# ScalarE's seeds and negation ahead of the turn, chosen rows kept for the patch, and an eighth place for expert weights

## Chip, cores and metric

One NeuronCore of a Trainium2 chip runs the kernel. The metric is device time in microseconds; the median of three runs before the change is 2925.41 (2921.63 to 2929.51). PE is TensorE's matmul, PEld its weight load, DVE is VectorE, ACT ScalarE, POOL GpSimd, SP SyncE.

## What is computed

The input `x` has 16 images of 128 channels and 128 x 128 places, all in fp32. The reference, cut to what matters:

```python
def _L0_conv_ref(x, w):                       # per image, n = 16384 places
    gram = jnp.einsum('bcn,bdn->bcd', xf, xf) / N
    y = jnp.einsum('bcd,bdn->bcn', gram, xf)
    return jnp.einsum('oc,bchw->bohw', w, y.reshape(B, C, H, W))

def _L0_ffn_ref(x, gate_w, gate_b, weight1, weight2):   # E=64 experts, K=8, H=512, O=128
    logits = jnp.einsum('bsd,ed->bse', x, gate_w) + gate_b
    probs = jax.nn.softmax(logits, axis=1)              # over the places
    vals, idx = jax.lax.top_k(probs.transpose(0, 2, 1), K)
    ...
    pooled = jnp.einsum('bked,bke->bed', gathered, topv)
    h = gelu(einsum('ebd,edh->ebh', [pooled, 1], weight1))
    out = einsum('ebh,eho->ebo', [h, 1], weight2)
    weighted = jnp.einsum('beo,bke->bkeo', out, topv)
    return zeros.at[batch, flat_idx].add(weighted)

x = x + _L0_conv_ref(_ln_c(x), conv_w)                  # norm over the channels
t = _to_tokens(x)
t = t + _L0_ffn_ref(_ln_t(t), gate_w, gate_b, weight1, weight2)
x = _from_tokens(t, x)
```

So each image needs its Gram matrix before its own update; each expert takes the 8 places with the largest softmax values; their normalized rows are pooled, run through the expert, and added back to the 512 chosen places of an image.

## The kernel before

An image is cut into 16 chunks (`NG`) of 1024 places, 256 chunks in all (`NCH`). One step `t` of the main loop works on several chunks at once, each at its own stage, on five engines with a hand-written order each; semaphores tie them together, and each engine runs its list strictly in that order.

- **TensorE** (loop in `tensor`): `conv(t)` multiplies chunk t by the image's matrix `BT`; `logits(t-3)`; `x2_back(t-2, h)` turns the two halves of the normalized tokens; `xT_tiles(t+19, h)` turns the two halves of a new chunk; `gram_tiles(t+16)` adds to the Gram matrix. When t is a multiple of 16 (a border) the image changes: `matrix` makes the next `BT` from the finished Gram matrix, and conv comes late in the step.
- **ScalarE** (loop in `scalar`): `copy_x2(t-2, h)` L495 and `copy_xT(t+19, h)` L489 empty the turned halves; `norm_z` L511 normalizes chunks t+16 (second half) and t+17 (first half) for the Gram product; `seed(t-1)` L501 and L503 is the first guess of the inverse root of the variances; `softmax_part(t-3)` L520 is the exponential with its sum. Before, the seed stands in the middle of the step, behind a copy of each kind, and the softmax at its end.
- **POOL** (loop in `gpsimd`): `variance(t-1)` L366 to L373, then it waits for the seed, `root(t-1)` L386 to L391, `scale_x2(t-1, h)` L398, and `negate_max(t-3)` L377 between the halves, on which the exponential waits. One step in two it issues an indirect gather L410 of 128 chosen rows (`G`) of an earlier image, and it weights them L423 (`weigh`).
- **VectorE** (loop in `vector`): `tokens(t, h)` L638 adds conv's result to the tokens, `stats_x2` L645 and `stats_x` L630 are statistics, `best(t-3)` L660 and L662 finds the 8 largest logits of the chunk with their places (the search). At a border best and stats_x come first. In steps 2 to 10 of a block it also chooses an image's rows (`choose_top` to `choose_weights`; `pick` L694 in four steps, two a step) and takes the statistics of the gathered rows L750.
- **SP** issues the loads of x (19 to 21 chunks ahead), the stores of tokens to `tok_scratch`, and the expert weights. `pool_rows` L924 and L925 on TensorE sums the weighted rows per expert into the bank that also holds the Gram matrix; `copy_pooled` L525 on ScalarE takes it out.

Of the expert weights, 16 groups (`NQ`) of 4 experts, each two loads of 1024 KB, `NS` = 7 have a place before the expert stage, where `load_w` L265 and L266 follows for a group when an earlier one is done with (`down_done`). Then, image by image, `patch` multiplies the expert rows by a selection matrix; `patch_add` adds the chosen token rows, which POOL fetches a second time (`gather_patch` L450); `scatter_patch` L458 writes them back to `tok_scratch`; SP loads the image's tokens, TensorE turns them L1029, ScalarE and VectorE copy them, and ScalarE's queue stores them to the output. The order of the change's surroundings on ScalarE before:

```python
if has_after(a): copy_x2(a, 0)
...
if u < NCH: copy_xT(u, 0)
if NG <= t + GRAM < NCH: norm_z(t + GRAM, 1, (0, 1))
if has_chain(t - 1): seed(t - 1)
if NG <= t + GRAM < NCH: norm_z(t + GRAM, 1, (2, 3))
if has_after(a): copy_x2(a, 1)
if u < NCH: copy_xT(u, 1)
if 0 <= t + GRAM + 1 < NCH: norm_z(t + GRAM + 1, 0, (0, 1, 2, 3))
if has_after(t - 3): softmax_part(t - 3)
```

## Time and profile before

| | |
|---|---|
| median of three runs | 2925.41 us |
| profiled execution: time, span | 2922.07, 2920.3 us |
| busy: PE, DVE, ACT, POOL | 2208.6, 2227.4, 1588.0, 1796.1 us |
| mean granted TensorE clock | 0.906 |
| moved by DMA | 606.00 MB, mean 208 GB/s |

The profile is of one execution. Busy time counts what an engine executes, without semaphores and the issue of transfers; the granted clock is the share of 2.4 GHz that the throttle let through. A wait is put down to the work whose end released it. Times in rows count from the start of the span. The shares are means over stages with different limits: a main loop to about 1910, its tail to 2093, the expert stage, and the output stage from 2197.

### The profile page before, as it was taken

The page shows a single profiled execution, that of the slowest core. Times are in us where ns is not written, and L with a number is a line of the kernel's source. Part 1 is how long each engine was busy: PE and PEld are TensorE (multiplying, and loading weights), DVE is VectorE, ACT ScalarE, POOL GpSimd, SP SyncE. Part 2 cuts the span into 40 slices and gives each one's busy share as a digit, 9 for nine tenths or more (in the row PEclk, how much of TensorE's full clock was granted, in tenths as well). Part 3 has the DMA queues.
Part 4 walks back from the last instruction along what each step waited for, and adds up shares of the span by engine and source line. Part 5 has one row for each costly group of instructions (what it writes and reads, how often), then busy time and mean ns, then how long its engine had stood idle before and what let it go on. Part 6 is the DMA issues. An engine that isn't in the chain of part 4 may idle for free.

```text
span 2920.3 us, 57475 instructions
## 1 busy us (share of the span) xinstructions
PE 2208.6 (76%) x16934; PEld 1859.2 (64%) x16934; DVE 2227.4 (76%) x8402; ACT 1588.0 (54%) x4456; POOL 1796.1 (62%) x5628
## 2 busy tenths in 40 slices
PE   7989899989899898998989989866443445544445
PEld 6777777777777777777777777754233344544445
DVE  6889999999999999999999999976443445534432
ACT  6777777777777777777777777732211121211212
POOL 5666777777777777777777777787603443324410
PEclk9999999999999999999999999997776776767767
DMA  4444444444444444444444444343559999999999
GB/s 153 147 142 136 148 133 152 139 144 143 141 143 142 143 143 145 141 140 144 143 141 147 138 144 142 133 149 120 195 200 372 390 396 384 407 393 383 407 388 413
DMA packets 211529, 606.00 MB, mean 208 GB/s; under 512 B 20240, under 2 KB 22608, under 8 KB 178320
## 3 DMA queue, kind: packets, MB, share of 16 engines
q1 hardware_dynamic: 181520, 442.90, 43.0%
q10 hardware_dynamic: 17408, 134.22, 11.3%
q0 software_dynamic: 12288, 25.19, 2.6%
q8 instruction: 137, 2.24, 0.3%
q14 instruction: 176, 1.44, 0.2%
HBM read 324.31 MB, written 277.94 MB: 206 GB/s over the span
## 4 chain that ended last, share of the span: by engine, by line
POOL 24%; PE 22%; DMA 20%; ACT 19%; issue 10%; DVE 3%; SPq 2%; POOLq 0%; ACTq 0%; DVEq 0%
POOL z L398 12%; PE bank L916 9%; DMA Y<-row_scratch 8%; ACT bank L520 6%; PE bank L886 5%; DMA out_dram<-Y 5%; ACT zT L511 5%; ACT Y L489 5%; PE bank L878 2%; DMA tok_scratch<-G,RU_all 2%; POOL wk L387 2%; POOL pr L391 2%; ACT p L503 2%; POOL wk L386 2%; DMA tok_scratch<-zT,RU_all 2%
## 5 line engine op out<-in xcount | busy, mean ns | idle before, releaser
L398 POOL TENSOR_SCALAR z<-Y,pr 128x128 f32<-128x128 f32 x2048 | 733.3, 375 | 26.6 <-POOL pr L391 0.4
L511 ACT ACTIVATE zT<-Y,pr 128x128 f32<-128x128 f32 x1984 | 653.4, 393 | 13.5 <-POOL pr L391 13.3
L908 PE MATMUL bank<-zT 128*128 128x128 f32 x4096 | 560.8, 282 | 121.7 <-ACT zT L511 121.7
L638 DVE SCALAR_TENSOR_TENSOR Y<-bank,pr,Y 128x128 f32<-128x128 f32 x2048 | 571.0, 341 | 50.8 <-PE bank L878 40.3
L908 PEld LDWEIGHTS bank<-zT 128*128 128x128 f32 x4096 | 494.4, 192 | 168.4 <-ACT zT L511 168.4
L495 ACT ACTIVATE x2c<-bank 128x512 f32<-128x512 f32 x512 | 299.8, 586 | 482.6 <-PE bank L886 482.6
L1029 PE MATMUL bank<-ident,X 128*128 128x128 f32 x2048 | 297.6, 316 | 348.5 <-DVE Y L859 130.2
L1029 PEld LDWEIGHTS bank<-ident,X 128*128 128x128 f32 x2048 | 280.7, 166 | 365.4 <-DVE Y L859 133.4
L878 PE MATMUL bank<-BT,X 128*128 128x128 f32 x4096 | 505.5, 278 | 1.1 <-DVE Y L638 1.1
L878 PEld LDWEIGHTS bank<-BT,X 128*128 128x128 f32 x4096 | 484.4, 195 | 1.7 <-DVE Y L638 1.5
L597 ACT ACTIVATE Y<-bank 128x512 f32<-128x512 f32 x256 | 143.2, 599 | 608.7 <-PE bank L1029 390.9
L645 DVE BATCH_NORM_STATS2 st<-Y 128x6 f32<-128x128 f32 x2048 | 442.6, 279 | 9.3
L630 DVE BATCH_NORM_STATS2 st<-Y 128x6 f32<-128x128 f32 x2048 | 416.2, 276 | 4.2 <-ACT Y L489 4.2
L916 PE MATMUL bank<-x2c,gwT 128*64 128x512 f32 x1024 | 284.6, 628 | 118.7 <-ACT bank L520 117.8
L886 PEld LDWEIGHTS bank<-ident,z 128*128 128x128 f32 x2048 | 234.1, 144 | 214.4 <-POOL z L398 186.6
L859 DVE COPY Y<-bank 128x512 f32<-128x512 f32 x256 | 165.9, 687 | 212.6 <-PE bank L1029 103.0
L886 PE MATMUL bank<-ident,z 128*128 128x128 f32 x2048 | 327.6, 286 | 0.0
L894 PE MATMUL bank<-ident,X 128*128 128x128 f32 x2048 | 306.2, 274 | 2.4 <-ACT Y L489 1.3
L489 ACT ACTIVATE Y<-bank 128x512 f32<-128x512 f32 x512 | 300.2, 586 | 11.8 <-PE bank L894 10.0
L386 POOL TENSOR_TENSOR wk<-p 128x16 f32<-128x16 f32 (+1 forms) x275 | 59.2, 215 | 304.5 <-ACT p L503 304.5
L894 PEld LDWEIGHTS bank<-ident,X 128*128 128x128 f32 x2048 | 240.8, 142 | 3.8 <-ACT Y L489 1.7
L660 DVE MAX8 cand<-bank 128x8 f32<-128x512 f32 x256 | 176.5, 690 | 83.6 <-PE bank L916 83.5
(134 smaller groups left out, 2363.9 us busy)
## 6 DMA issues: line engine op xcount, KB each, us to landing
X<-in_x_dram SPq DMA_DIRECT2D x256, 512.0 KB, 4.1
tok_scratch<-Y SPq DMA_DIRECT2D x256, 512.0 KB, 3.2
X<-tok_scratch SPq DMA_DIRECT2D x64, 2048.0 KB, 17.9
out_dram<-Y ACTq DMA_DIRECT2D x64, 2048.0 KB
X<-in_L_ffn_weight_dram SPq DMA_DIRECT2D x24, 1024.0 KB, 11.6
Y<-in_L_ffn_weight_dram SPq DMA_DIRECT2D x8, 1024.0 KB, 11.5
Y<-row_scratch SPq DMA_DIRECT2D x32, 128.0 KB, 28.7
G<-tok_scratch,RU_all POOLq DMA_INDIRECT x176, 3.7
```

Of the source, the lines that this page charges most:

```text
L398: ins = pool.tensor_scalar(z2[:, (2 * a + h) % 3, i % 4, :], Y[:, a % RY, i, :], pr[:, a % RP, 8 + i:9 + i], 1.0, ALU.mult, ALU.mult)
L489: act.activation(Y[:, u % RY, 4 * h:4 * h + 4, :].rearrange("p t c -> p (t c)"), XT[h][:, :], ACT.Copy).then_inc(xT_copied, 1)
L511: ins = act.activation(zT[:, w % 2, 4 * h + i, :], Y[:, w % RY, 4 * h + i, :], ACT.Copy, scale=pr[:, t % RP, 4 * h + i:4 * h + i + 1])
L630: ins = dve.bn_stats(st[:, t % 2, i, :], Y[:, u % RY, i, :])
L638: ins = dve.scalar_tensor_tensor(tile, bank[h][:, (i % 4) * 128:(i % 4 + 1) * 128], pr[:, (a - 18) % RP, i:i + 1], tile, ALU.mult, ALU.add)
L645: ins = dve.bn_stats(st[:, a % 2, 8 + i, :], Y[:, a % RY, i, :])
L878: ins = pe.matmul(bank[h][:, i * 128:(i + 1) * 128], X[:, a % RX, h, i * 128:(i + 1) * 128], BT[:, :], start=True, stop=True)
L886: ins = pe.transpose(TC[h][:, i * 128:(i + 1) * 128], z2[:, (2 * a + h) % 3, i, :], ident[:, :])
L894: ins = pe.transpose(XT[h][:, i * 128:(i + 1) * 128], X[:, u % RX, h, i * 128:(i + 1) * 128], ident[:, :])
L908: ins = pe.matmul(GM[:, 0:128], z, z, start=(v % NG == 0 and i == 0), stop=(v % NG == NG - 1 and i == 7))
L916: ins = pe.matmul(LG[h * E:(h + 1) * E, :], gwT[:, :], x2c[:, h, :], start=True, stop=True)
L1029: ins = pe.transpose(bank[m % TB][:, i * 128:(i + 1) * 128], xin[n % NW][:, q // 4, (q % 4) * 4 + i, :], ident[:, :])
```

## The change

On ScalarE, except at a border, the second half's four normalizations and the seed move to the front of the step, ahead of the copies; the softmax moves ahead of the first half's normalizations, and makes the negated maximum itself, where POOL made it before. The pooling products move from the end of step 15 of a block into the border step, behind conv and ahead of the second `xT_tiles` half; the gathers, the rows' statistics and the weights come one step later. SP stores each image's gathered rows, before they are weighted, to `kept_scratch`, and loads them from there for the patch in place of POOL's second gather; POOL's weighting waits for the store. The normalized tokens' buffers `zT`, `z2` and `x2c` become one, `F`, whose first 4096 columns are an eighth place for expert weights once the last logits are done. The third patch buffer moves into `Y`. The diff, with the lines that only name a semaphore left out:

```diff
-FETCH = 32
-TAKEN = 40
-TURN = 47
-LATE_FETCH = {B - 3: NCH - NG, B - 2: NCH - 7}
+FETCH = 33
+TAKEN = 41
+TURN = 48
+LATE_FETCH = {B - 3: NCH - NG + 1, B - 2: NCH - 7}
...
-NS = 7
+NS = 8
...
+    kept = nc.dram_tensor("kept_scratch", (B, 128, K * C), f32, kind="Internal").ap()
...
-        zT = sb("zT", [128, 2, 8, 128])
-        z2 = sb("z2", [128, 3, 4, 128])
-        x2c = sb("x2c", [128, 2, 512])
+        F = sb("F", [128, 4608])
+        zT = F[:, 0:2048].rearrange("p (s t c) -> p s t c", s=2, t=8)
+        z2 = F[:, 2048:3584].rearrange("p (s t c) -> p s t c", s=3, t=4)
+        x2c = F[:, 3584:4608].rearrange("p (h n) -> p h n", h=2)
...
-        Wf = [Xf[:, s * 4096:(s + 1) * 4096] for s in (1, 2, 3, 4, 0)] + [Yf[:, s * 4096:(s + 1) * 4096] for s in range(NS - NW)]
+        Wf = [Xf[:, s * 4096:(s + 1) * 4096] for s in (1, 2, 3, 4, 0)] + [Yf[:, s * 4096:(s + 1) * 4096] for s in range(2)]
+        Wf.append(F[:, 0:4096])
...
-        G2 = [G, Yf[:, YE + 10624:YE + 11648].rearrange("p (k c) -> p k c", k=K), zT[:, 0, :, :]]
+        G2 = [G, Yf[:, YE + 10624:YE + 11648].rearrange("p (k c) -> p k c", k=K), Yf[:, YE + 12160:YE + 13184].rearrange("p (k c) -> p k c", k=K)]
...
+            def keep_rows(b):
...
+                if b < B - 1:
+                    sp.wait_ge(gathered, 128 * (b + 1))
+                else:
+                    for q in range(K // 2):
+                        sp.wait_ge(last_gathered[q], 32)
+                sp.dma_start(kept[b], G[:, :, :].rearrange("p k c -> p (k c)")).then_inc(rows_kept, 16)
...
             for t in range(0, LAST + 1):
...
+                for b in range(B):
+                    if t == taken_at(b) and b < B - 1:
+                        keep_rows(b)
...
+                if g == NS - 1:
+                    sp.wait_ge(logit_done, NCH)
...
+            keep_rows(B - 1)
...
             def load_rb(b):
...
+            def load_kept(b):
...
+                if b >= 3:
+                    sp.wait_ge(scattered[b % 3], 128 * (b // 3))
+                sp.dma_start(G2[b % 3].rearrange("p k c -> p (k c)"), kept[b]).then_inc(g_loaded[b % 3], 16)
...
+            sp.wait_ge(rows_kept, 16 * B)
...
+            sp.wait_ge(pool_rows_done, B)
+            for b in range(3):
+                load_kept(b)
...
+                    load_kept(b + 3)
...
         @block.gpsimd
         def _(pool):
...
-            def negate_max(a):
-                pool.wait_ge(max_ready, a + 1)
-                pool.tensor_scalar(negm[:, a % 2:a % 2 + 1], cand[:, (a // NG) % 2, a % NG, 0:1], -1.0, 1.0,
-                                   ALU.mult, ALU.mult).then_inc(negm_ready, 1)
...
             def root(t):
...
             def weigh(b, part):
...
+                pool.wait_ge(rows_kept, 16 * (b + 1))
...
-                if has_after(t - 3):
-                    negate_max(t - 3)
...
-            def gather_patch(b, k):
-                if b >= 3:
-                    pool.wait_ge(scattered[b % 3], 128 * (b // 3))
-                pool.indirect_dma_start(out=G2[b % 3][:, k, :], out_offset=None, in_=tok_rows[b][:, :],
-                                        in_offset=bass.IndirectOffsetOnAxis(ap=RU_all[:, b, k:k + 1], axis=0)
-                                        ).then_inc(g_loaded[b % 3], 16)
...
             def scatter_patch(b, k):
...
-            pool.wait_ge(pool_rows_done, B)
-            for s in range(RY):
-                pool.wait_ge(tok_stored[s], 16 * ((NCH - 1 - s) // RY + 1))
-            for b in range(3):
-                for k in range(K):
-                    gather_patch(b, k)
...
-                    if 3 <= w + 1 < B:
-                        gather_patch(w + 1, 2 * k)
-                        gather_patch(w + 1, 2 * k + 1)
...
         @block.scalar
         def _(act):
...
             def softmax_part(a):
...
+                act.wait_ge(max_ready, a + 1)
+                act.activation(negm[:, a % 2:a % 2 + 1], cand[:, (a // NG) % 2, a % NG, 0:1], ACT.Copy, scale=-1.0
+                               ).then_inc(negm_ready, 1)
...
             for t in range(FIRST, LAST + 1):
...
+                border = has_after(t) and t % NG == 0
+                if not border and NG <= t + GRAM < NCH:
+                    norm_z(t + GRAM, 1, (0, 1, 2, 3))
+                if not border and has_chain(t - 1):
+                    seed(t - 1)
...
-                if has_after(t) and t % NG == 0:
+                if border:
...
-                if NG <= t + GRAM < NCH:
-                    norm_z(t + GRAM, 1, (0, 1))
-                if has_chain(t - 1):
+                if border and has_chain(t - 1):
...
-                if NG <= t + GRAM < NCH:
-                    norm_z(t + GRAM, 1, (2, 3))
+                if border and NG <= t + GRAM < NCH:
+                    norm_z(t + GRAM, 1, (0, 1, 2, 3))
...
+                for b in range(B):
+                    if t == turned_at(b):
+                        copy_pooled(b)
...
+                if has_after(t - 3):
+                    softmax_part(t - 3)
...
-                if has_after(t - 3):
-                    softmax_part(t - 3)
...
-                    if at(t, TURN) is not None:
-                        act.wait_ge(pool_rows_done, at(t, TURN) + 1)
...
-                for b in range(B):
-                    if t == turned_at(b):
-                        copy_pooled(b)
...
             def patch_add(b):
...
-                dve.wait_ge(g_loaded[b % 3], 128 * (b // 3 + 1))
+                dve.wait_ge(g_loaded[b % 3], 16 * (b // 3 + 1))
...
+                    pe.wait_ge(pooled_ready, pos0(v // NG - 3))
...
             def matrix(i):
...
-                pe.wait_ge(pooled_ready, pos0(i - 2))
...
-                if u < NCH:
-                    xT_tiles(u, 1)
...
+                for b in range(B):
+                    if t == turned_at(b):
+                        pool_rows(b)
+                if u < NCH:
+                    xT_tiles(u, 1)
...
-                for b in range(B):
-                    if t == turned_at(b):
-                        pool_rows(b)
```

## Rows read from the trace of the kernel before

**Rows 1.** By stretches: length, busy us of PE, PEld, DVE, ACT, POOL; clock, DMA, GB/s

```profile
439.36:1789.63 1350.27, 1222.19 (x9396) 1020.55 (x9395) 1279.08 (x5314) 978.10 (x2884) 1027.68 (x3554) 1.00 0.43 143
...
787.22:794.76 7.54, 6.81 (x54) 5.65 (x54) 6.71 (x27) 5.47 (x16) 5.04 (x20) 1.00 0.44 141
...
807.67:811.55 3.88, 3.88 (x37) 3.88 (x36) 3.81 (x17) 3.25 (x10) 3.53 (x13) 1.00 0.42 102
...
1910.52:2093.00 182.48, 102.35 (x582) 73.10 (x584) 109.19 (x432) 46.88 (x119) 127.29 (x390) 0.76 0.39 130
...
2093.00:2151.00 58.00, 35.58 (x469) 20.13 (x462) 33.06 (x63) 17.85 (x22) 18.79 (x18) 0.80 1.03 362
...
2197.00:2920.00 723.00, 341.51 (x2464) 320.30 (x2464) 300.37 (x501) 143.22 (x256) 222.07 (x220) 0.71 0.98 397
```

**Rows 2.** Chain of waits in a body step: start us, us, what

```profile
692.47 0.22 ACT p L503
...
693.98 1.42 POOL z L398 x4
...
695.59 0.79 ACT bank L520 x2
...
696.51 1.08 PE bank L916 x4
...
698.70 0.59 ACT Y L489
```

**Rows 3.** Waits of VectorE in 75 to 1911: us in total, times, longest us

```profile
DVE cand L660 <- PE bank L916: 46.6, 15, 4.0
...
DVE Y L638 <- PE bank L878: 34.2, 60, 3.1
```

**Rows 4.** Timeline, POOL, one gather step: start us, us, engine, operation

```profile
705.68 0.25 POOL L366 TENSOR_TENSOR wk<-st 128x16 f32<-128x16 f32 x1
...
713.22 0.25 POOL L366 TENSOR_TENSOR wk<-st 128x16 f32<-128x16 f32 x1
```

**Rows 5.** Timeline at the border of chunk 96, TensorE and VectorE

```profile
801.11 1.90 PE L924 MATMUL bank<-fold,G 128*128 128x64 f32 x16
...
804.52 0.70 DVE L660 MAX8 cand<-bank 128x8 f32<-128x512 f32 x1 [2.99 <-PE bank L916]
...
806.57 1.95 PE L878 MATMUL bank<-BT,X 128*128 128x128 f32 x16
...
807.67 1.12 DVE L638 SCALAR_TENSOR_TENSOR Y<-bank,pr,Y 128x128 f32<-128x128 f32 x4
...
810.14 1.95 PE L878 MATMUL bank<-BT,X 128*128 128x128 f32 x16
```

**Rows 6.** By stretches, two borders without pooling products, columns as in rows 1

```profile
180.72:194.97 14.25, 11.49 (x77) 8.56 (x76) 9.72 (x39) 9.01 (x29) 7.84 (x31) 0.88 0.23 75
...
303.92:316.81 12.89, 10.13 (x77) 7.99 (x77) 9.72 (x38) 9.00 (x29) 7.84 (x31) 1.00 0.23 84
```

**Rows 7.** Timeline of the tail, POOL and VectorE

```profile
1921.08 0.18 POOL L377 TENSOR_SCALAR negm<-cand 128x1 f32<-128x1 f32 x1
...
1992.65 0.95 POOL L410 DMA_INDIRECT G<-tok_scratch,RU_all  x1 [6.63 <-issue]
...
2072.86 0.49 DVE L750 BATCH_NORM_STATS2 st<-G 128x6 f32<-128x128 f32 x2 [0.93 <-DMA G<-tok_scratch,RU_all]
...
2077.50 2.54 POOL L423 TENSOR_SCALAR G<-G,rw 128x128 f32<-128x128 f32 x6
```

**Rows 8.** DMA queue in 2093 to 2151 (MB, share); the page's DMA issues

```profile
q0 software_dynamic: 608, 1.25, 6.1%
...
tok_scratch<-Y SPq DMA_DIRECT2D x256, 512.0 KB, 3.2
```

**Rows 9.** Timeline, POOL beside a pick

```profile
732.12 1.70 POOL L398 TENSOR_SCALAR z<-Y,pr 128x128 f32<-128x128 f32 x4
...
733.22 0.35 DVE L694 SCALAR_TENSOR_TENSOR junk<-iota,posf,rtab 128x128 f32<-128x128 f32 x1
```

More of the change, by code:

```diff
@@ L169, in build @@
         rows_stored = sem("rows_stored")
+        rows_kept = sem("rows_kept")
         gathered = sem("gathered")
```

## Prediction

> **What bounds the kernel now.** I read the time by stage first: of 2920.3 us of span, the loop over the 256 chunks takes from 75 to about 1910, a tail without new input to 2093, the expert stage some 85 from there, and the output stage from 2197 to the end. The view by stretches gives each stage its limit [rows 1]. In the body (439 to 1790, eleven blocks of 16 chunks in 1350.3) VectorE is busy 1279.1, 95%; TensorE runs at full granted clock. In 2093 to 2151 the DMA engines are full (1.03) at 362 GB/s, and from 2197 on again (0.98) at 397 GB/s. An ordinary step with no choosing in it lasts 7.54, and VectorE works 6.71 of it.
>
> Who sets the 7.54 stands in the chain of waits [rows 2]: ScalarE's copies, its seed at 692.47, POOL's root and scaling (693.98), POOL's negation, the exponential at 695.59, TensorE's logits at 696.51, the turn, and ScalarE's copy of the next step at 698.70. It is a ring: the seed stands behind the copies on ScalarE, so root, scaling, negation and the next exponential wait for the turn, which waits for the logits, which wait for the exponential. In choosing steps VectorE is the longer one. So what a reordering can win in the loop is what VectorE waits for TensorE: 46.6 at the search for the best (15 times, up to 4.0) and 34.2 at the token update, together 80.8 [rows 3]. The rest of its idle time is the gap between instructions and stays.
>
> **ScalarE's reordering.** With four normalizations and the seed first, then the four copies, then the softmax, no engine goes round that ring any more. What is late next? TensorE is busy at most 6.81 in an ordinary step, ScalarE 5.47 and the negation, POOL its own turn, VectorE 6.71 and about 0.07 of gaps: VectorE, at 6.8 [rows 1]. The rings that remain are shorter. From the end of VectorE's search the exponential and its read take 0.79, the logits 1.08 [rows 2], with releases about 2.2; VectorE asks for those logits only a step less the search's own 1.4 later, 5.4. About 3 us are free, and a late POOL is felt by VectorE only beyond them. POOL in a step with a gather goes from its first instruction at 705.68 to the next at 713.22, 7.54 with the negation in it [rows 4]; without its 0.18 [rows 7] 7.36, against 1279.1 / 176 = 7.27 busy and some 0.1 of gaps that VectorE needs in the mean step of a block, and 8 of 16 steps gather: level at worst. So I take all the 80.8 but 4 us at the two ends, where the first chunk's own start (a wait of 3.1) and POOL's turns at the end hold: **76.8 gained**, if nothing new comes in. Two things do, both at the block's border.
>
> **The pooling products at the border.** Sixteen matmuls for the pooled rows (1.90) and two more stand today between the last Gram product and the logits [rows 5], on the way to the search. They move behind the border's conv. VectorE's wait of 2.99 ahead of the border's search is counted above as gained; by my estimate conv can start 1.6 after VectorE's last step ends (logits at -1.3, first half turned by 0.2, matrix and copy by 1.35, two more turns), and VectorE has 3.1 of its own until it needs it. But the next chunk's conv now stands behind conv, pooling products, half a turn and the Gram products, which also wait for the pooled copy. Today the two convs start 3.57 apart (806.57 and 810.14) [rows 5], 32 matmuls at 0.112, while VectorE needs 3.88 for the step between [rows 1]. With 18 matmuls of products and 4 of half a turn more, 2.0 and 0.45, and 0.05 for the copy they start about 6.05 apart, at 7.65; VectorE is ready at 7.0 and gets its first bank 1.1 later than conv starts, as at 806.57 to 807.67: at 8.75. That is a new stall of **1.8**, at the 12 borders of chunks 48 to 224 that carry these products and a Gram product behind them: 21.6 given back. Bounds: 0 (the conv is that much earlier) and 2.4 (the pooled copy waits in ScalarE's queue longer), 0 to 29.
>
> **The granted clock at the border.** Without the products TensorE idles from its last Gram product to the logits, by my estimate 1.8. The trace has two borders without them and otherwise alike: one lasted 14.25 at a mean granted clock of 0.88, the other 12.89 at 1.00 [rows 6]. So a fall to half clock, 1.2 GHz, costs 1.36, and came once in two. For 14 borders I take half, 14 x 0.68 = 9.5 given back; bounds 0 and 19. Loop: 76.8 - 21.6 - 9.5 = **45.7**.
>
> **Negation on ScalarE.** 256 instructions leave POOL and come to ScalarE. A narrow one costs ScalarE 0.22 [rows 2], and its 5.47 of 7.54 [rows 1] hides it; uncovered, 256 x 0.22 = 56. In the body POOL had room. In the tail POOL is the bound, with two gathers in a step, and the negation takes 0.18 of its turn [rows 7]: 17 steps x 0.18 = **3.1**, bounds 0 and 4.
>
> **Kept rows.** Sixteen stores of 512 KB go into SP's queue, with a wait for the gather; behind it stand loads 19 chunks ahead and token stores, DMA is 43% busy, so nothing. POOL's weighting now waits for the store, two steps after the last gather was issued: 15 us for landing and store together, covered. For the last image the weighting starts at 2077.50 [rows 7]; the last gather has landed by 2072.9, when its statistics start, and a store of 512 KB, as the tokens', lands after 3.2 [rows 8], so about 1 us of cover. If a transfer ahead is still running, all of it comes out one for one: 0 to 8. I take 0. The one-step shift of gather, statistics and weighting changes no count.
>
> **The softmax of chunk 254** now stands behind the pooled copy in the tail, which costs up to 2, and its predecessors no longer wait for POOL, which gains as much: 0, bounds -2 to 2. POOL also stood 6.63 between two gathers there with nothing to wait for in the profile [rows 7]; instructions shift, so this may vanish or come twice: -7 to 7.
>
> **The eighth place.** A group's weights are two loads of 1024 KB. Nine groups are loaded in the full stretch now, eight after: 2.10 MB at 362 GB/s = 5.8. The third new preload is issued after the last logits, in time ahead of the last gathers. Patch gathers of the first three images move 1.25 MB in the same stretch on POOL's queue, 6.1% of 58 us or 3.5 [rows 8]; as plain loads they are issued before the first weight load, when the engines are idle. Expert stage: **9.3**, bounds 4 and 11.
>
> **Patch rows in the output stage.** 104 gathers of 64 KB, 6.8 MB, become 13 loads. At the gathers' rate above, 1.25 MB in 3.5 us or 353 GB/s, they take 19.3; at the stage's 397 [rows 1] 17.1: **2.2**. That POOL issues 128 fewer is worth nothing where DMA is full. Bounds 0 and 5.
>
> **Sum:** 45.7 + 3.1 + 9.3 + 2.2 = 60.3. The profiled execution took 2922.07, so 2862; it lies 3.3 under the median of 2925.41, so I predict **2865**.
>
> **Rivals.** (a) *POOL held by the picks.* Four scalings take 1.70 beside a pick (0.35 each, two in a step) and 1.42 otherwise [rows 2, 9]. In the new order picks meet the gathers' issue. If each pair costs POOL 0.7 there, a gather step takes 8.1 against VectorE's 6.71 + 0.70 + 0.1 = 7.5, and four pick steps leave POOL 2.4 behind. Were the 3 us of room not there, this costs up to 2.4 in 12 blocks: **2893**. For it: POOL's turn is near VectorE's. Against: the step with the gathered rows' statistics, right behind, is longer for VectorE and lets POOL catch up. [...]
>
> (b) *No stall at the border* and full clock there, because the Gram product overlaps better than I think: 31 less, **2834**.
>
> (c) *The change does not reach the steps*: the ring closes through the seed instead of through the copies, steps stay at 7.5, and only tail, expert and output stage gain 14.6: **2911**. For it: ScalarE now stands at the seed until POOL's variance is done, with four copies behind it. Against: the 3 us above.
>
> (d) *Slower: half clock in ordinary steps.* If the small waits ahead of the logits let TensorE's clock fall as in the tail (0.76 granted in 1910 to 2093, against 1.00 in the body [rows 1]), its 6.81 become 9.0 against 7.67 now, 240 x 1.3 more: about **3220**. It decides once over a quarter of the time is at half clock. Against: the body has such waits now and ran at 1.00.
>
> **How the numbers follow.** Forecast 0.66, (a) 0.10, (b) 0.09, (c) 0.10, (d) 0.05. 0.3%, 8.8 us, is about what a measurement can tell from no change. (c) lies at that edge and gives half to each side: faster 0.66 + 0.10 + 0.09 + 0.05 = 0.90, same 0.05, slower 0.05. The range 2832 to 2897 holds forecast, (a) and (b), 0.85, less the forecast's own ends.
>
> **What would show it.** Ordinary steps of 6.8 where they were 7.54; VectorE's waits for TensorE in the loop near 30 instead of 80.8, now ahead of the second chunk of a block; logits at a border at 1.08 or, at half clock, 1.97; POOL waiting for the seed 0.6 a step; the full stretch of weight loads some 9 shorter; the output stage within 3 of 723. Wrong would be: blocks still near 122.7, TensorE's clock below 0.95 in the body, or POOL standing at the kept rows.

## The result, and the profile after

The changed kernel takes **2832.26 us** (median of 4 runs, 2831.06 to 2835.37) against 2926.15 for the kernel before beside it: a ratio of 0.9682, 95% interval 0.9665 to 0.9698. 2865 was forecast, and the range began at 2832. So the direction was right and the gain half as large again as forecast: 93.9 instead of 60. The median lies 0.3 inside the lower end of the range, so that it lies inside at all is luck.

The profiled execution took 2833.31, its span is 2831.5. From the two traces, in the order of time (the loop runs from VectorE's first token update of chunk 0 to that of chunk 240, the tail to the first expert product, the expert stage to the first scatter, the output stage from the first block's load to the end):

| | before | after | change | forecast |
|---|---|---|---|---|
| loop | 1835.4 | 1772.7 | -62.7 | -45.7 |
| tail | 175.5 | 173.4 | -2.1 | -3.1 |
| expert stage | 91.1 | 85.0 | -6.1 | -9.3 |
| output stage | 723.1 | 705.5 | -17.6 | -2.2 |
| the rest of the span | 95.2 | 94.9 | -0.3 | 0 |

The stages add up to 88.8 of the 93.9; the rest is that the profiled execution before was 4.1 under its median and the one after 1.1 above.

By stretches of the changed kernel, columns as in [rows 1]: two borders without pooling products, the body, the step of chunk 94, the first step of chunk 96's block, the stretch of weight loads, the output stage.

```profile
169.73:180.73 11.00, 9.08 (x62) 7.45 (x61) 9.70 (x40) 7.82 (x26) 6.41 (x26) 0.84 0.29 97
288.20:297.85 9.65, 7.72 (x65) 6.75 (x64) 9.55 (x39) 8.48 (x26) 6.86 (x26) 1.00 0.20 74
...
415.18:1730.13 1314.95, 1191.25 (x9399) 1012.70 (x9398) 1268.45 (x5313) 1007.98 (x3058) 995.69 (x3376) 0.99 0.46 151
757.23:763.92 6.69, 6.55 (x54) 5.58 (x53) 6.62 (x29) 5.59 (x18) 5.25 (x20) 1.00 0.50 160
773.56:779.63 6.07, 6.05 (x55) 5.84 (x54) 3.88 (x17) 4.29 (x14) 4.48 (x16) 1.00 0.50 172
2028.50:2076.00 47.50, 27.86 (x408) 16.20 (x400) 26.79 (x51) 14.25 (x18) 0.00 (x0) 0.86 1.03 367
2126.00:2831.50 705.50, 343.88 (x2464) 323.77 (x2464) 300.04 (x501) 141.53 (x256) 115.76 (x116) 0.72 1.00 406
```

Eleven blocks take 1314.95 instead of 1350.27 [rows 1], with VectorE busy 96%. Chunk 94's step, 7.54 before, is 6.69, and VectorE works 6.62 of it. The step behind the border, 3.88 before, is 6.07. The full stretch of weight loads is 47.5 instead of 58. The output stage moves the same 286.7 MB at 406 instead of 397 GB/s. About half of what the loop's steps gained lies at the borders: between VectorE's token updates, the last step of a block went from 12.9 to 9.65 (45.3 over the loop) and the steps in the middle gave 44.6, while the first steps lost 27.2.

VectorE's waits in the changed kernel's loop (us in total, times, longest):

```profile
DVE Y L650 <- PE bank L890: 30.6, 16, 2.4
DVE cand L672 <- PE bank L929: 2.8, 3, 1.5
```

Of the 80.8 in [rows 3], 33.4 are left: the search hardly waits any more, and nearly all the rest is one new place. Timelines of the changed kernel at the border of chunk 96, TensorE and VectorE (start, us, operation, idle time before it):

```profile
765.52 1.95 PE L921 MATMUL bank<-F 128*128 128x128 f32 x16
769.39 1.08 PE L929 MATMUL bank<-F,gwT 128*64 128x512 f32 x4 [1.92 <-ACT bank L531]
...
772.21 1.95 PE L890 MATMUL bank<-BT,X 128*128 128x128 f32 x16
774.00 1.90 PE L937 MATMUL bank<-fold,G 128*128 128x64 f32 x16
...
776.58 2.02 PE L921 MATMUL bank<-F 128*128 128x128 f32 x16
778.44 1.95 PE L890 MATMUL bank<-BT,X 128*128 128x128 f32 x16
...
779.63 1.13 DVE L650 SCALAR_TENSOR_TENSOR Y<-bank,pr,Y 128x128 f32<-128x128 f32 x4 [2.12 <-PE bank L890]
```

Two things are to be read here. The next chunk's conv (778.44) starts 6.23 after the border's (772.21), behind pooling products and Gram products, and VectorE stands 2.12 for it. And TensorE stands 1.92 ahead of the logits, at the very place that the pooling products left.

### The profile page after: what moved, and what is told of

It reads as the page before. It is cut to its first block, busy times and chain, and to the rows that moved or that the text cites. A ratio compares the mean times of both kernels' runs of the same rounds, so it can differ in the third digit from the quotient of the medians.

```text
span 2831.5 us, 57118 instructions
## 1 busy us (share of the span) xinstructions
PE 2163.5 (76%) x16934; PEld 1849.6 (65%) x16934; DVE 2211.8 (78%) x8402; ACT 1627.4 (57%) x4712; POOL 1621.2 (57%) x5244
## 4 chain that ended last, share of the span: by engine, by line
DVE 58%; DMA 20%; PE 8%; POOL 7%; issue 5%; SPq 1%; ACT 1%; DVEq 0%; POOLq 0%; ACTq 0%
DVE Y L650 17%; DVE st L657 13%; DVE st L642 11%; DMA Y<-row_scratch 7%; DVE cidx L674 6%; DMA out_dram<-Y 5%; DVE cand L672 5%; DMA tok_scratch<-Y,RU_all 4%; DMA tok_scratch<-G,RU_all 2%; POOL F L423 2%; PE bank L890 1%; PE bank L1024 1%; PE bank L921 1%; PE bank L1041 1%; PE bank L937 1%
## 5 line engine op out<-in xcount | busy, mean ns | idle before, releaser
L423 POOL TENSOR_SCALAR F<-Y,pr 128x128 f32<-128x128 f32 x2048 | 717.4, 370 | 26.6 <-POOL pr L416 0.5
L519 ACT ACTIVATE F<-Y,pr 128x128 f32<-128x128 f32 x1984 | 607.7, 389 | 4.6 <-POOL pr L416 4.6
L921 PE MATMUL bank<-F 128*128 128x128 f32 x4096 | 502.3, 276 | 7.8 <-ACT F L519 7.6
L921 PEld LDWEIGHTS bank<-F 128*128 128x128 f32 x4096 | 478.1, 192 | 14.1 <-ACT F L519 11.3
L929 PE MATMUL bank<-F,gwT 128*64 128x512 f32 x1024 | 286.1, 632 | 197.2 <-ACT bank L531 192.7
L898 PEld LDWEIGHTS bank<-ident,F 128*128 128x128 f32 x2048 | 233.7, 144 | 221.2 <-issue 118.4
L898 PE MATMUL bank<-ident,F 128*128 128x128 f32 x2048 | 329.8, 286 | 2.8 <-POOL F L423 2.6
L503 ACT ACTIVATE F<-bank 128x512 f32<-128x512 f32 x512 | 300.1, 590 | 29.8 <-PE bank L898 29.6
L475 POOL DMA_INDIRECT tok_scratch<-Y,RU_all x80 | 81.1, 1014 | 308.9 <-DVE Y L820 185.3
L509 ACT ACTIVATE lnv<-vv 128x16 f32<-128x16 f32 (+1 forms) x275 | 59.2, 215 | 323.0 <-POOL vv L403 323.0
## 6 DMA issues: line engine op xcount, KB each, us to landing
Y<-kept_scratch SPq DMA_DIRECT2D x10, 512.0 KB, 27.8
```

The lines of the kernel that those rows point to most:

```text
L423: ins = pool.tensor_scalar(z2[:, (2 * a + h) % 3, i % 4, :], Y[:, a % RY, i, :], pr[:, a % RP, 8 + i:9 + i], 1.0, ALU.mult, ALU.mult)
L503: act.activation(x2c[:, h, :], TC[h][:, :], ACT.Copy).then_inc(x2c_copied, 1)
L519: ins = act.activation(zT[:, w % 2, 4 * h + i, :], Y[:, w % RY, 4 * h + i, :], ACT.Copy, scale=pr[:, t % RP, 4 * h + i:4 * h + i + 1])
L898: ins = pe.transpose(TC[h][:, i * 128:(i + 1) * 128], z2[:, (2 * a + h) % 3, i, :], ident[:, :])
L921: ins = pe.matmul(GM[:, 0:128], z, z, start=(v % NG == 0 and i == 0), stop=(v % NG == NG - 1 and i == 7))
```

## The experiments

The runs were made on three chips, on which the kernel before took 2925.6 (order_only to products_back), 2933.9 (seed_back to kept_slices) and 2927.8 (the rest); they are compared by their ratio to it. Stages are from each run's trace.

| run | us | ratio to before | 95% | loop | tail | expert | output |
|---|---|---|---|---|---|---|---|
| changed kernel | 2832.3 | 0.9682 | 0.9665-0.9698 | 1772.7 | 173.4 | 85.0 | 705.5 |
| order_only | 2858.4 | 0.9765 | 0.9749-0.9781 | 1771.3 | 175.5 | 91.2 | 723.9 |
| gathers_back | 2857.8 | 0.9762 | 0.9746-0.9778 | 1772.6 | 173.2 | 88.7 | 728.3 |
| seven_places | 2833.6 | 0.9683 | 0.9667-0.9699 | 1772.4 | 173.2 | 86.9 | 704.8 |
| products_back | 2811.5 | 0.9610 | 0.9594-0.9626 | 1747.2 | 172.6 | 85.2 | 705.9 |
| seed_back | 2869.1 | 0.9778 | 0.9762-0.9794 | 1802.4 | 177.7 | 84.2 | 705.5 |
| negate_pool | 2850.6 | 0.9717 | 0.9700-0.9733 | 1784.6 | 176.2 | 85.4 | 704.1 |
| gathers_last | 2881.3 | 0.9822 | 0.9805-0.9838 | 1769.6 | 176.6 | 88.8 | 748.0 |
| kept_slices | 2844.4 | 0.9690 | 0.9673-0.9707 | 1771.2 | 175.9 | 89.0 | 711.3 |
| row_early | 2832.9 | 0.9674 | 0.9661-0.9688 | 1772.0 | 173.8 | 83.6 | 705.7 |
| row_early_seven | 2835.5 | 0.9688 | 0.9675-0.9702 | 1768.6 | 172.7 | 85.4 | 704.4 |
| products_back_row_early | 2805.9 | 0.9583 | 0.9570-0.9596 | 1746.3 | 172.8 | 83.2 | 706.5 |
| gathers_first | 2885.6 | 0.9852 | 0.9837-0.9867 | 1773.0 | 173.7 | 88.2 | 759.4 |

Stages that two kernels have in common repeat within 4.5 in the loop, 4 in the tail, 1.2 in the expert stage and 2.5 in the output stage with plain loads. The output stage with the mixed gathers was 723.1, 723.9 and 728.3 in three kernels. Smaller differences decide nothing.

### The order alone: order_only

```diff
-NS = 8
+NS = 7
...
-    keep_rows(b)
...
-    pool.wait_ge(rows_kept, 16 * (b + 1))
...
-    load_kept(b)
+    gather_patch(b, k)
```

> The changed kernel without kept rows and without the eighth place: ScalarE's new order, its negation and the later pooling products alone. If the loop's gain is that order's and nothing else in the change reaches the loop, the loop from the first chunk's token update to chunk 240's stays at 1773 as in the changed kernel, the tail to the first expert product at 173 to 174, and the expert and output stages come back to 91 and 723: 2926 - 63 - 2 = 2861 (2856 to 2866). Rival: the kept rows cost the loop some of its gain (16 stores of 512 KB and a wait on GpSimd that is not needed here); then the loop would be 5 or more shorter than 1773 and the time 2855 or less.

As the first theory had it: the loop keeps its whole gain, the expert and output stages fall back to those of the kernel before. The kept rows cost the loop nothing.

### The seed and the negation: seed_back and negate_pool

```diff
-    if not border and NG <= t + GRAM < NCH: norm_z(t + GRAM, 1, (0, 1, 2, 3))
-    if not border and has_chain(t - 1): seed(t - 1)
     if has_after(a): copy_x2(a, 0)
...
     if u < NCH: copy_xT(u, 0)
-    if border and has_chain(t - 1): seed(t - 1)
-    if border and NG <= t + GRAM < NCH: norm_z(t + GRAM, 1, (0, 1, 2, 3))
+    if NG <= t + GRAM < NCH: norm_z(t + GRAM, 1, (0, 1))
+    if has_chain(t - 1): seed(t - 1)
+    if NG <= t + GRAM < NCH: norm_z(t + GRAM, 1, (2, 3))
```

> The changed kernel with ScalarE's seed and the second half of the normalizations back between its copies, where they stood; the negation stays on ScalarE, the pooling products stay late, and so does all else. If the seed's place is what closed the ring (theory of the prediction), the waits of VectorE for TensorE come back in good part: the loop grows by 25 to 47 from 1773, time 2857 to 2880. Rival: the ring is already cut by the negation's move, since the exponential no longer waits for GpSimd's root; then the loop stays within 5 of 1773 and the time within 5 of 2832.

The loop grew by 29.7. VectorE's waits in the loop of this run:

```profile
DVE Y L648 <- PE bank L888: 41.1, 42, 2.8
DVE cand L670 <- PE bank L927: 17.8, 15, 2.0
```

58.9 instead of 33.4: so the place of the seed, together with the second half's normalizations, which this run moves back with it, carries 29.7 of the loop's 62.7, as the prediction's theory wanted.

```diff
-    act.activation(negm[...], cand[...], ACT.Copy, scale=-1.0).then_inc(negm_ready, 1)
...
     scale_x2(t - 1, 0)
+    negate_max(t - 3)
     scale_x2(t - 1, 1)
```

> The changed kernel with the negation back on GpSimd, between the two halves of its scaling; the seed stays first. If the seed's place alone breaks the ring, the loop stays at 1773 (within 4), and the tail from chunk 240 to the first expert product grows from 173.4 by at most 17 x 0.18 = 3.1: time 2832 + 2 to 5. Rival: GpSimd now waits in the middle of its turn for VectorE's search, and the second half of the scaling with it, so the turn and the logits come late; then VectorE's waits for TensorE come back, the loop grows by 15 to 47 and the time is 2847 to 2880.

Neither: the loop grew by 11.9, less than the rival's 15 and more than nothing. Timelines of this run at the border of chunk 96, VectorE and POOL:

```profile
767.38 0.69 DVE L676 MAX8 cand<-bank 128x8 f32<-128x512 f32 x1
...
769.51 0.19 POOL L407 TENSOR_SCALAR negm<-cand 128x1 f32<-128x1 f32 x1
...
771.87 0.70 DVE L676 MAX8 cand<-bank 128x8 f32<-128x512 f32 x1 [0.68 <-PE bank L933]
```

VectorE's search had found the maximum at 768.07; POOL negates it at 769.51, behind root and four scalings, and the border's search, which comes first in its step, is 0.7 late. A block's last step takes 10.2 to 10.5 at 14 borders, where it was 9.65 (11.0 at half clock, three times), and 12.96 instead of 9.19 at the last, where TensorE's granted clock was 0.87 as well: together 9.7 of the 11.9. In other steps there was room, as forecast. No run undoes the softmax's place ahead of the normalizations by itself, so what it carries of the loop's gain is not shown.

### The products at the border: products_back

```diff
-TURN = 48
+TURN = 47
...
     conv(t, 0)
     conv(t, 1)
-    pool_rows(b)
     xT_tiles(u, 1)
     gram_tiles(v, 0)
     gram_tiles(v, 1)
+    pool_rows(b)
```

with the copy of the pooled rows behind that of the Gram matrix again.

> The changed kernel with the pooled rows' products and their copy at their old place, behind the last Gram product of a block and ahead of the border's logits, and ScalarE's new order kept. In the changed kernel TensorE stands 1.92 between that Gram product and the logits, so the 2.1 of products fit there almost for nothing, and the stall of 2.1 to 2.2 ahead of a block's second chunk goes, at 12 or 13 borders, with the falls to half clock (6 or 7 of 1.37): 2832 - 0.9 x 2.1 x 13 - 8 = 2799 (2794 to 2808). Rival: the products delay the border's logits in full, and VectorE waits 2 ahead of its search instead of 2.1 ahead of the next chunk; then the time stays at 2825 to 2832.

The loop is 25.5 shorter, and the ratios of the times differ by 21 us. That is well clear of the rival's 0 to 7, and short of the 24 to 38 that the expected 2794 to 2808 stood for. Its body (columns as in [rows 1]):

```profile
412.15:1705.78 1293.63, 1187.48 (x9396) 1011.86 (x9395) 1271.48 (x5315) 1006.42 (x3059) 997.13 (x3378) 1.00 0.47 153
```

VectorE's waits over its loop:

```profile
DVE Y L652 <- PE bank L892: 2.3, 1, 2.3
DVE cand L674 <- PE bank L930: 2.1, 1, 2.1
```

And its timeline of TensorE at the border of chunk 96:

```profile
756.89 1.95 PE L922 MATMUL bank<-F 128*128 128x128 f32 x16
758.68 1.90 PE L938 MATMUL bank<-fold,G 128*128 128x64 f32 x16
760.41 0.39 PE L939 MATMUL bank<-fold,wt 128*128 128x64 f32 x2
760.77 1.08 PE L930 MATMUL bank<-F,gwT 128*64 128x512 f32 x4
```

The products fill the place in which TensorE stood: the logits start 3.88 behind the Gram product, 3.87 in the changed kernel without them. VectorE's waits fall from 33.4 to 4.4, the step behind the border from 6.1 to 4.0 at the 12 borders with products (25.3 in all), and no border falls to half clock any more, where 3 did (4.1; one of the three, at chunk 16, has no products). Some 4 came back, most of it in choosing steps. VectorE is busy 98% of the body. So the stall that the forecast priced as a new cost was avoidable, and the move of the products was the one part of the change that lost time.

### The gathers and the output stage

gathers_back is the changed kernel with `gather_patch` for `load_kept`; the rows are still stored.

> The changed kernel with the rows for the patch gathered again by GpSimd from the tokens, as before; the rows are still kept, and the eighth place stays. If the gain of 17.6 in the output stage and part of the expert stage's 6 are the replaced gathers, the output stage (first block loaded to the end) comes back from 705.4 to 723 and the expert stage grows by 1 to 4: 2832 + 17.6 + 2.5 = 2852 (2848 to 2856). Rival: the output stage is shorter for another reason (weights and rows in other places of memory, an earlier start); then it stays near 705 and the time near 2835.

+22.8 in the output stage and +3.7 in the expert stage, together a little more than the expected 17.6 and 2.5. The replaced gathers are the cause. Against order_only, which has the same output stage, the kept rows save 18.4; why that stage took 4.4 longer in gathers_back is not shown. The transfers by queue in the output stage (packets, MB, share; q1 is SP's, q10 ScalarE's, q0 POOL's), first of the kernel before:

```profile
q1 hardware_dynamic: 19488, 137.63, 46.9%
q10 hardware_dynamic: 17408, 134.22, 45.6%
q0 software_dynamic: 7040, 14.43, 5.6%
```

The same of the changed kernel:

```profile
q1 hardware_dynamic: 21360, 144.45, 50.2%
q10 hardware_dynamic: 17408, 134.22, 46.3%
q0 software_dynamic: 3712, 7.61, 3.0%
```

And of gathers_back:

```profile
q1 hardware_dynamic: 19488, 137.63, 46.9%
q10 hardware_dynamic: 17408, 134.22, 45.2%
q0 software_dynamic: 7040, 14.43, 5.4%
```

The sum of the shares is the time in packets, the rest of the stage is time in which the engines stood empty. Before: 98.1% of 723.0, 709.3 in packets and 13.7 empty. After: 99.5% of 705.5, 702.0 and 3.5. gathers_back: 97.5% of 728.6, 710.4 and 18.2. So of the 17.6, some 7 are packets and 10 is empty time.

```diff
-    sp.dma_start(G2[b % 3].rearrange("p k c -> p (k c)"), kept[b])
+    for k in range(K):
+        sp.dma_start(G2[b % 3][:, k, :], kept[b][:, k * C:(k + 1) * C])
```

> The changed kernel with each image's kept rows loaded in eight transfers of 64 KB, in pieces of 512 bytes as the gathers have them, from SyncE's queue instead of one transfer in pieces of 4 KB: the gathers' bytes and piece size without GpSimd. If the price of the gathers is their packets' own time (19.3 against 15.1 for the kept loads), 4.2 comes back: output stage 709.6, time 2836.5 (2834 to 2839). Rival: small pieces cost more than their time in the packets, by holding up the large ones, and carry the whole difference: 720 to 728, time 2847 to 2855. If neither, 2832, and GpSimd's part is all of it.

The queues of kept_slices in its output stage:

```profile
q1 hardware_dynamic: 34464, 144.45, 51.0%
q10 hardware_dynamic: 17408, 134.22, 46.0%
q0 software_dynamic: 3712, 7.61, 2.9%
```

The gathers' bytes in the gathers' pieces, without POOL, cost 5.9 in the output stage, nearer to the first theory's 4.2 than to 22.8, and 4.0 in the expert stage, which nobody had forecast: there the pieces alone match the gathers' whole price (3.7). 13104 packets more took 51.0% of 711.6 less 50.2% of 705.5, so 8.7 us of all 16 engines, or 11 ns of one engine each. By the Trainium skill (DMA: Bandwidth & Descriptors, "Why small descriptors are slow (HBM only)") a packet has a fixed overhead of about 3 cycles beside its bytes; the sign agrees. The median moved less than the trace (0.9690 against 0.9682, intervals overlap).

What is left, some 17 of 22.8 (12.5 of the 18.4 against order_only), is put down to POOL's part: SP waits for scatters ahead of the loads of a block, and the gathers stand between the scatters. Two runs moved them, all eight behind a round's scatters (gathers_last) or all eight ahead:

```diff
     for k in range(K // 2):
         scatter_patch(w, k)
         scatter_patch(w - 1, K // 2 + k)
-        gather_patch(w + 1, 2 * k)
-        gather_patch(w + 1, 2 * k + 1)
+    for k in range(K):
+        gather_patch(w + 1, k)
```

> As the run with the gathers put back (output stage 728, total 2857.8), but in each round GpSimd issues all eight scatters first and the eight gathers of the image after the next behind them, so no scatter waits for the issue of a gather. If what the gathers cost is the delay of the scatters behind which the blocks are loaded (eight issues of 1.0 and 0.3 between them, 10 in a round), the output stage comes down by most of the 9 us that the DMA engines idle more there: 719, time 2849. Rival: the late landing of the gathers holds VectorE's addition, and the next scatters with it; then it grows instead, 732 or more, time 2862 or more. If only the packets' own time counts, nothing moves: 728, 2858.

> As the run with the gathers put back (output stage 728), but in each round GpSimd issues the eight gathers of the next image ahead of the scatters, in the time in which it waits for VectorE's addition anyway (8 to 37 a round). Then neither do the scatters wait for a gather's issue nor does a gather land late. If the position in GpSimd's order is the larger part of the gathers' price, the output stage comes down to what the small pieces leave, 711 to 714. Rival: a gather costs by itself (indirect, in the way of the large transfers); then it stays at 720 to 728.

Both orders are worse than the mixed one. The whole output stage of gathers_last by stretches (columns as in [rows 1]):

```profile
2130.00:2878.10 748.10, 354.21 (x2464) 332.99 (x2464) 300.49 (x501) 144.23 (x256) 221.60 (x220) 0.70 0.95 383
```

That of gathers_first:

```profile
2130.00:2889.70 759.70, 355.56 (x2464) 332.92 (x2464) 300.67 (x501) 143.65 (x256) 221.44 (x220) 0.70 0.93 377
```

The packets are the same (share x length 711 and 707); what grows is the empty time, to some 37 and 53. gathers_last went as its rival said: VectorE's addition waits 57.6 in all for gathers to land, 33.9 in gathers_back. gathers_first misses both of its expectations: it was to cure both delays and is the slowest of all. SP's waits for scatters ahead of a block's loads in the changed kernel (us in total, times, longest):

```profile
SPq L355 <- DMA tok_scratch<-Y,RU_all: 283.3, 10, 35.1
SPq L355 <- DMA tok_scratch<-G,RU_all: 170.4, 6, 34.4
```

In gathers_back:

```profile
SPq L352 <- DMA tok_scratch<-Y,RU_all: 306.6, 10, 36.3
SPq L352 <- DMA tok_scratch<-G,RU_all: 173.8, 6, 34.0
```

In gathers_first:

```profile
SPq L352 <- DMA tok_scratch<-Y,RU_all: 325.6, 10, 37.1
SPq L352 <- DMA tok_scratch<-G,RU_all: 185.9, 6, 35.8
```

453.7, 480.4 and 511.5: from kernel to kernel SP waits 27 and 31 longer, and the stage grows by 23 and 31. So the block loads come later where the gathers are worse placed, and the engines then stand empty. Why the earliest place is the worst can be read in part from POOL's timeline of gathers_first:

```profile
2420.32 0.98 POOL L470 DMA_INDIRECT G<-tok_scratch,RU_all  x1 [5.65 <-DMA tok_scratch<-G,RU_all]
...
2430.71 1.00 POOL L478 DMA_INDIRECT tok_scratch<-Y,RU_all  x1 [0.30 <-issue]
```

The first gather of a round goes into the buffer whose scatters the round before issued last, so it waits for them to land: 46.6 over 13 rounds, up to 5.7. The eight issues then take 10 more, and in 4 of the 13 rounds, as here at 2430.71, the scatters start right behind them, where in gathers_back POOL still waited 9 to 10 for VectorE. In gathers_back the gathers' issue falls between scatters, each of which waits for the one before it of its image to land; POOL's idle time for those landings is 91.7 there and 193.7 in the changed kernel. How much of the 31 each of these is, no run takes apart. By the Trainium skill (DMA: Bandwidth & Descriptors, "Issuing engines are not separate DMA queues") issuing from several engines saves only issue time, usually small beside the transfer; here the order on the issuing engine weighed more than the pieces, since what stood behind it was a chain.

### The eighth place: seven_places, row_early and row_early_seven

seven_places sets `NS = 7` and leaves all else.

> The changed kernel with seven places for expert weights instead of eight; nothing else is undone. If the place is worth what its transfer takes in the full stretch (2.1 MB at 362 GB/s, 5.8), less what the preload now delays the last gathers and the keeping store (some 2), the time is 2832 + 4 = 2836 (2834 to 2838), and the last weighting starts 1 to 2 earlier. Rival: the stretch was not set by the loads; then nothing changes, 2832.

+1.3, within the interval of the changed kernel, where 4 was expected: too small to tell from nothing in the time, 1.9 in the trace's expert stage. The transfers do end earlier with eight places, but VectorE of the changed kernel's timeline stands here:

```profile
2073.24 1.46 DVE L795 TENSOR_SCALAR Y<-Y,R_all,W_all 128x512 f32<-128x512 f32 x3 [7.67 <-DMA Y<-row_scratch]
```

It is the load of image 2's chosen rows, queued on SP behind the weights of group 14; the expert groups behind it on VectorE wait too. Two runs issue it three groups earlier:

```diff
+    if g == 3:
+        load_rb(2)
     load_w(g + NS)
-    if g == 6:
-        load_rb(2)
```

> The changed kernel with the load of image 2's chosen rows (128 KB, two transfers) issued ahead of group 11's weights instead of behind group 14's. In the changed kernel VectorE stands 7.7 at that load near the end of the expert stage, TensorE 8.5 behind it, and the last four groups then follow 3 apart although their weights have landed. If that wait is what the eighth place's shorter stretch of loads ran into, the last expert product comes 4 (2 to 6) earlier after the first one than the 64.3 of the changed kernel: time 2828 (2826 to 2830), ratio to before 0.967. Rival: the end is set by the weights' landing and the groups behind it; then nothing moves.

> The same earlier load of image 2's rows with seven places. If the eighth place saves its transfer in full once the row load is out of the way, this run is 4 to 6 longer than the one with eight places and the earlier load (in the trace: 5 in the expert stage), where with the late load the place gave 1.4 to 1.9. Rival: the place is worth 1 to 2 in any case; then the two differ by that.

Misses, both; of the second its rival, 1 to 2, came true. The wait of 7.67 is gone, but the expert stage gains only 1.4, hardly more than its repeat, and the place is worth 1.8 as before. VectorE's timeline of row_early shows what holds the groups instead:

```profile
2066.84 0.29 DVE L834 COPY Y<-bank 128x128 f32<-128x128 f32 x1 [2.57 <-DMA eout_scratch<-Y]
...
2072.35 0.29 DVE L834 COPY Y<-bank 128x128 f32<-128x128 f32 x1 [2.52 <-DMA eout_scratch<-Y]
```

Each group waits for the store of an expert result two groups back, 5.5 apart, as the groups ahead of the 7.67 already did in the changed kernel (2.21 and 2.29). That this store is the next limit is read from the trace; no run took it away.

### Both gains together: products_back_row_early

> The pooled rows' products at their old place and the earlier load of image 2's rows, together. The stages lie one behind the other, so the gains add: span 2806 - 4 = 2802, time 2807 and ratio to before 0.9595 if the earlier load gives 4, and 2811 with 0.961 if it gives nothing.

**2805.9, ratio 0.9583**, faster than the changed kernel by more than the intervals. The span is 2.1 shorter than with the products alone, and the two intervals just overlap: the products are shown to pay, the earlier row load is not by itself.

## Why the prediction was right and wrong

**What bounds.** VectorE as the limit of the loop held: 95% busy before, 96% after, 98% in products_back. The waits of [rows 3] were the right budget. The ring was there (seed_back), but not where the text put it: "an ordinary step with no choosing in it lasts 7.54" was read from chunk 94, one of the few steps of a block with it. Two steps earlier the kernel before already ran at VectorE's pace, by stretches:

```profile
773.34:780.03 6.69, 6.21 (x50) 5.21 (x47) 6.62 (x28) 4.96 (x15) 4.88 (x19) 1.00 0.49 159
```

"Steps of 6.8 where they were 7.54" came true for chunk 94, and most steps had nothing to win. The sum did not suffer, because it was made from the waits and not from steps times 0.74. Nor was the old place of the products on the path, as the text had it: by [rows 6] a border without them lasted 12.89 at full clock, and the one of chunk 96, with them, 12.91 by the ends of [rows 1].

**Loop, 45.7 forecast, 62.7 measured.** Of VectorE's waits 47.4 went (80.8 less 33.4), close to the 45.7, but in part because two errors cancel. The border's stall was the right mechanism at the right place and nearly sized: 6.05 between the convs by the working, 6.23 in the trace; 1.8 by the working, 2.1 in the trace, 25.8 at the 12 borders for 21.6, inside 0 to 29. The half clock was over-sized: 1.36 each was right (11.00 at 0.84 against 9.65), "one in two" was not: 3 of 14 borders, 4.1 for 9.5; the changed kernel and eight runs with the same loop together had 23 in 126. The waits that are left elsewhere come to 3.5 for the 4 at the two ends.

What was missed altogether is VectorE's own time: over the loop its busy time fell from 1726.8 to 1711.7, although the instructions are the same and as long one by one. Their single times add up to 2224.3 and 2222.3, and their records overlap by 497.6 and 510.6: one instruction's record starts before the record ahead of it has ended. So 47.4 of waits and 15.1 of busy time make the 62.7. The step that failed is "what a reordering can win in the loop is what VectorE waits for TensorE", which took the busy time as fixed. "The rest of its idle time" did stay: 27.8 before, 27.6 after. That the overlap grew because VectorE stood 19 times instead of 75 is argued, not shown by itself; seed_back, where it stood 57 times, has 498.7 of it.

**Negation, tail.** 3.1 forecast, 2.1 measured, and 2.8 with the negation put back. Tails of kernels that are alike there lie between 172.7 and 176.6, and on the chip of negate_pool (176.2) those of kept_slices and gathers_last, with the negation on ScalarE, took 175.9 and 176.6, so the runs don't decide this term. That POOL has room in the body was wrong at one place, the border: 9.7 there.

**Kept rows, pooled softmax.** Nothing in the loop and nothing at the last weighting, as forecast.

**Expert stage, 9.3 forecast, 6.1 measured.** "2.10 MB at 362 GB/s = 5.8" took it that the transfers set the end of the stage. The full stretch did get some 10 shorter; behind it row matching and stores set the pace, and the place is worth 1.9. The gathers' 3.5 was right in size (3.7), and by kept_slices their small pieces are the reason.

**Output stage, 2.2 forecast, 17.6 measured.** The step that failed is the sentence "That POOL issues 128 fewer is worth nothing where DMA is full", and the bounds of 0 to 5 with it. A share of 0.98 over 723 us is 13.7 us of empty engines by the queues' shares, and the gathers were a part of what made them; with them gone 3.5 are left. The packets' own saving was under-sized as well, 7 for 2.2. I had priced a transfer by its bytes and not asked what stands behind its issue on POOL and who waits for that.

**The rivals.** (a) did not happen: steps with picks last 7.51 in the changed kernel, the same from the first to the last of the four, so POOL lost nothing from step to step. (b) named the time, 2834, but not the reason: the stall it denied is there. (c) is refuted by the loop's 62.7 and (d) by the body's granted clock, 0.99. The measured time stands at the range's lower end because two terms, 15 of VectorE's busy time and 15 in the output stage, were priced at nothing.

## What to carry to other kernels

Sum what an order can win from the waits of the limiting engine, and read several steps before calling one ordinary. Before moving work off one queue to make room, look whether the engine stands idle at the old place: the products at the border cost nothing there and 2.1 at the new one. A full transfer stage at 0.98 still has time in it; price a software gather there by the chain that its issuing engine carries, and a transfer taken out of a stage only up to the next wait.

## What the runs showed of the hardware

The same 6.8 MB in pieces of 512 bytes made a stage of full transfers 5.9 longer in the trace than in pieces of 4 KB, 11 ns of one DMA engine a packet (kept_slices; one trace each). POOL takes 0.94 to 1.87 to issue an indirect transfer and mostly 0.30 between two, whether it gathers or scatters. And a border whose TensorE stands 1.9 fell to half clock, 1.2 GHz, in 23 of 126 cases in nine runs, at different borders from run to run, and in none of the 24 where that time was filled with the products (products_back and products_back_row_early).
